# Second attention of a two-layer kernel: TensorE's score and value products in groups of two steps

## The chip, the cores and the metric

The kernel runs on one core of one Trainium2 chip. The metric is the time of one execution in device microseconds (us). Its five engines run their own instruction streams and wait for each other through semaphores: TensorE (PE in the profile, with its weight loads as PEld), VectorE (DVE), ScalarE (ACT), GpSimd (POOL) and SyncE (SP), which here issues the transfers.

## The reference

Two transformer blocks over 4 sequences of 2048 tokens with 256 features. Each has an attention, a feed-forward part and two layer norms. The change is in the attention of the second block, which has 16 heads of 16 features and a causal mask:

```python
q = (x @ Wq.T).reshape(B, S, H, Dh)
k = (x @ Wk.T).reshape(B, S, H, Dh)
v = (x @ Wv.T).reshape(B, S, H, Dh)
q, k = _rope(q, k)
scale = 1.0 / np.sqrt(Dh)
scores = jnp.einsum('bqhd,bkhd->bhqk', q, k) * scale
causal = jnp.triu(jnp.ones((S, S), dtype=bool), k=1)
scores = jnp.where(causal, -jnp.inf, scores)
attn = jax.nn.softmax(scores, axis=-1)
out = jnp.einsum('bhqk,bkhd->bqhd', attn, v).reshape(B, S, H * Dh)
return out @ Wo.T
```

## The kernel before

The program is a row of phases: a setup, the projections of the first block, its attention, a middle phase (rest of the first block and the projections of the second), the second attention (`attend_phase` with `layer == 1`), and a last phase. The change is in the second attention alone; in the profile that is the stretch from 2602 to 3680 us.

**Tiling.** The attention runs over 16 sets (4 sequences by 4 groups of 4 heads). In a set the 2048 queries are 4 groups of 512 columns and the 2048 keys are 16 blocks of 128. A *step* takes one block of 128 keys against 512 queries, for the 4 heads of the set. Blocks on the diagonal, where only part of the queries count, are put together two to a step (384 and 128 columns, or 256 and 256), and such a step is *masked*. That makes 34 steps a set, 544 in all, each of the same amount of work.

**One step in the second attention.**

- `scores(S, pair)`: for two heads TensorE multiplies 128 keys by 512 queries (bf16, 99 rows: q and k are split in parts) into two of PSUM's banks. A step has two pairs, so four score products, each 128x512.
- ScalarE takes the exponential of a pair in one instruction (`prob`, 128x1024, L985), so two a step, 1088 in all.
- In masked steps VectorE clears the masked columns of `prob` (`diagonal`, L1042).
- `weigh(S)`: TensorE multiplies `prob` by the values, in fp32, with 32 columns of the array for each of the four heads, which run side by side. The profile shows it as two groups of four matmul records. They add into one of two banks (6 and 7) until the query group ends; then VectorE transposes and divides (`normalise`, from L1022) and SP stores the result and loads a later group's q, k and v (`load(n + QU)`).

**Buffers.** PSUM has eight banks. Six (three pairs) take the scores. Pair number i = 2S + pair goes to the bank pair i mod 3, so its score products wait until the exponential of pair i - 3 has been taken. `prob` has R = 4 buffers, one a step; the exponential of step S waits for the value products of step S - R.

```python
if layer == 1:
    pr.wait(pe, 2 * S + pair - 3)
bank = QK0 + (h if layer == 0 else 2 * ((2 * S + pair) % 3) + h % 2)
pv.wait(act, S - R)
```

**Order.** Nothing schedules: each engine's stream stands as the loops write it. TensorE's loop for the second attention is, per step S: `scores(S + 1, 0)`, `weigh(S - 2)`, `scores(S + 1, 1)`. In a row that reads: four score products (the second pair of one step, the first of the next), then the value products of one step. LAG = 2 is the distance of the value products. A wait stands on the weight load ahead of the first product that needs it.

Of the kernel before, what the change touches and what calls it, by code (L numbers as in the profile page):

```python
# [267 lines left out]
def project_phase(nc, kn, layer, w, x_d, NB=B):  # L268
# [8 lines left out]
    N, NG = NB * NTB, NB * GB  # L277
    R = 4
    RP = 8 if rope else NTL
# [6 lines left out]
    with ExitStack() as ctx:  # L286
# [17 lines left out]
        parts = ph.sb("parts", [P, RP, 3, TG], BF16)  # L304
        rem = ph.sb("rem", [P, R, TG])
        vs = ph.sb("vs", [P, 2, TT, H, VW])
        if rope:
            xs = ph.sb("xs", [P, GB, TT, D])
            qcos, qsin = (ph.sb(n, [P, R, TG]) for n in ("qcos", "qsin"))
            cos_s, sin_s = ph.sb("cos", [P, T]), ph.sb("sin", [P, T])  # L310
            sqr = ph.sb("sqr", [P, R, TG], BF16)
            nrm = ph.sb("nrm", [P, 2, NG])
# [7 lines left out]
        def tile_of(J):  # L320

            G, j = divmod(J, NTL)
            kind, m = tiles[j]
            return G, G // GB, G % GB, j, kind, m, rows_of[kind], J % R, J % RP

# [80 lines left out]
        def _(act):  # L406
# [28 lines left out]
            for s in range(N + L_HI):  # L435
                if rope and 1 <= s <= N:
                    others(*divmod(s - 1, NTL))
                if s >= L_HI:
# [4 lines left out]
                    if rope:  # L443
                        rot.wait(act, J)
                        hi.done(act.activation(parts[0:n, rp, 0], qcos[0:n, r], ACT.Copy))

                        norm.wait(act, (J - R) // 2)
                        sq.done(act.activation(sqr[:, r], qcos[:, r], ACT.Square))
# [199 lines left out]
def attend_phase(nc, kn, layer, w, after):  # L648
# [4 lines left out]
    steps = even_steps()  # L653
    NST = len(steps)
    ends = [[g for g in range(GB) if max(i for i, (ps_, _) in enumerate(steps) if any(p[0] == g for p in ps_)) == s] for s in range(NST)]
    kept_at = [sum(1 for _, m in steps[:s] if m) for s in range(NST)]
    N_SET = B * NHQ
    N = N_SET * NST
    NG = N_SET * GB
    ND = sum(1 for _, m in steps if m)  # L660
    R = 4
    LAG = 2
    QU, KU = 3, 6
    QK0, E0, O0 = 0, 4, 6
# [31 lines left out]
    with ExitStack() as ctx:  # L696
# [47 lines left out]
        def at(S):  # L744

            it, s = divmod(S, NST)
            return (it, s) + steps[s]
# [104 lines left out]
        def _(pe):  # L852
# [31 lines left out]
            def piece(S, place):  # L884
                if piece_at(S, place):
                    project(*piece_at(S, place))

            def scores(S, pair):
                it, _, pieces, _ = at(S)
                if pieces[0][1] == 0 and pair == 0:  # L890
                    n = it * GB + pieces[0][0]
                    pe.wait_ge(stacks_in[n % QU], (n // QU + 1) * (16 * N_LOAD))
                    if n == 1:
                        pe.wait_ge(ones_in, 16)
                if layer == 1:
                    pr.wait(pe, 2 * S + pair - 3)
                elif pair == 0:
                    th.wait(pe, S - 1)
                for h in (2 * pair, 2 * pair + 1):
                    bank = QK0 + (h if layer == 0 else 2 * ((2 * S + pair) % 3) + h % 2)  # L900
                    for g, kb, q0, col, w in pieces:
                        n, c = it * GB + g, it * GB + kb // CB
                        keys = k_s[c % KU][:, h, (kb % CB) * P:(kb % CB + 1) * P]
                        mm = pe.matmul(ps[:, bank, col:col + w], keys, q_s[n % QU][:, h, q0:q0 + w], start=True, stop=True)  # L904
                if layer == 1 or pair == 1:
                    qk.done(mm)

            def extra(S, h):
                it, _, pieces, masked = at(S)

                sc.wait(pe, S * HQ + h - 2)
                for g, kb, q0, col, w in pieces:
                    n, c = it * GB + g, it * GB + kb // CB
                    mm = pe.matmul(ps[:, E0 + h % 2, col:col + w], g_s[c % KU][:, (kb % CB) * P:(kb % CB + 1) * P], f_s[n % QU][:, h, q0:q0 + w], start=True, stop=not masked)  # L914
                    if masked:
                        mm = pe.matmul(ps[:, E0 + h % 2, col:col + P], kn["identb"][:], kn["mask_kq"][:], start=False, stop=True)  # L916
                ex.done(mm)

            def weigh(S):
                it, s, pieces, masked = at(S)  # L920
                if layer == 0:
                    pr.wait(pe, S)
                elif masked:
                    kept.wait(pe, (it * ND + kept_at[s]) * 2 + 1)
                else:
                    pr.wait(pe, S * 2 + 1)
                for g, kb, q0, col, w in pieces:
                    n, c = it * GB + g, it * GB + kb // CB
                    if kb == 0:

                        o_tr.wait(pe, n - 2)
                        X = it - 1 if g == 0 else it
                        if g in ahead and 0 <= X < NX:

                            bg_ev.wait(pe, X * NU + ahead[g])
                    for h in range(HQ):
                        mm = pe.matmul(ps[VW * h:VW * (h + 1), O0 + n % 2, q0:q0 + w], v_s[c % KU][:, kb % CB, h * VW:(h + 1) * VW], prob[:, S % R, h, col:col + w], start=kb == 0, stop=g in ends[s] and (g, kb) == [p[:2] for p in pieces if p[0] == g][-1])  # L937
                pv.done(mm)

            scores(0, 0)  # L940
            scores(0, 1)
            for S in range(N + LAG):
                if layer == 1 and S + 1 < N:
                    scores(S + 1, 0)
                if S >= LAG:
                    weigh(S - LAG)
                if layer == 0 and S < N:
                    extra(S, 0)
                    extra(S, 1)
                    piece(S, "a")  # L950
                    if S + 1 < N:
                        scores(S + 1, 0)
                if S + 1 < N:
                    scores(S + 1, 1)
                if layer == 0 and S < N:
                    extra(S, 2)
                    extra(S, 3)
                    piece(S, "b")
# [1030 lines left out]
def two_blocks(nc, a, out):  # L1989

    with ExitStack() as ctx:
# [48 lines left out]
        with ExitStack() as stage:  # L2040
            kn["f0"], kn["g0"] = (stage.enter_context(nc.sbuf_tensor(n, shape, BF16)) for n, shape in (("f0", [FROWS + 3, HQ, TG]), ("g0", [FROWS + 3, TG])))
            with ExitStack() as first:
                kn["first"] = {n: first.enter_context(nc.sbuf_tensor(f"first_{n}", shape, F32)) for n, shape in
                               (("wq", [P, DC, D]), ("wk", [P, DC, D]), ("wv", [P, DC, D]), ("w12", [P, DC, NF]), ("xt", [P, GB, DC, TG]))}
                setup_phase(nc, kn, {"tw": a["tw"], "tr": a["L0_attn_transforms"], "kernel0": chunked(a["L0_ffn_kernel"]), "scalars": a["scalars"]}, w0)
                project_phase(nc, kn, 0, w0, None, NB=1)
            row_max_phase(nc, kn, 0, w0)
            attend_phase(nc, kn, 0, w0, (chunked(a["wo0"]), x0))
        middle_phase(nc, kn, {"wo": chunked(a["wo0"]), "a": a["ffn_a_t"], "b": a["L0_ffn_b"], "bias": a["bias"], "wq": chunked(a["wq1"]),
                              "wk": chunked(a["wk1"]), "wv": chunked(a["wv1"]), "cos": a["cos"], "sin": a["sin"]}, x0, kn["x2_d"])  # L2050
        row_max_phase(nc, kn, 1)
        attend_phase(nc, kn, 1, None, (chunked(a["wo1"]), kn["x2_d"]))
        post1_phase(nc, kn, {"wo": chunked(a["wo1"]), "wr": chunked(a["wr1"]), "wk": chunked(a["wkf1"]), "wv": chunked(a["wvf1"]),
                             "mu": a["mu"]}, kn["x2_d"], out)
# [62 lines left out]
```

How the kernel before makes its waits and increments, by code:

```python
def wait(eng, sem, value, passed, apart=False):  # L51
    eng.wait_ge(sem, value)
    if apart or eng.engine in APART:
        eng.sem_inc(passed, 1)
# [46 lines left out]
    def link(self, eng, ins):  # L103
        ins.then_inc(self.sem, 1)
        self.n += 1
        eng.wait_ge(self.sem, self.turn * self.per_turn + self.n)
# [55 lines left out]
        @block.sync  # L162
        def _(sp):
            sp.wait_ge(done, 1)
            with nc.allow_non_contiguous_dma(reason="small table"):
                for d in range(6):
                    sp.dma_start(tr[6 + d:7 + d, :, :], ins["tr"][:, d, :].rearrange("t (o e) -> o e t", o=1)).then_inc(loaded, 16)
# [1 line left out]
            sp.dma_start(w[:], ins["kernel0"]).then_inc(loaded, 16)  # L170
            sp.dma_start(sc[:, 0:4], ins["scalars"]).then_inc(loaded, 16)
            first = kn["first"]
            for gq in range(GB):
                sp.dma_start(first["xt"][:, gq], w_first["xt"][:, :, gq * TG:(gq + 1) * TG]).then_inc(kn["first_x_in"][gq], 16)
                if gq == 0:
                    for name in ("w12", "wq", "wk", "wv"):
                        sp.dma_start(first[name][:], w_first[name]).then_inc(kn["first_w_in"], 16)
            sp.wait_ge(zeroed, 1)
            n = 0
            for part in range(3):
                for half in range(B * H // 32):
                    sp.dma_start(kn["shift_d"][part, half * 32:half * 32 + 32, :], zero[0:32, :]).then_inc(zeroed, 16)
                    n += 16
            sp.wait_ge(zeroed, 1 + n)
```

## Time and profile before

| | us |
|---|---|
| median of 3 runs (3957.8 to 3959.95) | 3957.81 |
| the profiled execution | 3962.9 |
| its span | 3960.8 |
| stretch of the second attention's exponentials | 1075.8 |
| PE busy in that stretch | 1072.01 |
| ACT busy in that stretch | 1054.50 |
| DVE busy in that stretch | 318.11 |

Busy time counts an engine as busy while any record of it is open. A score product's record lasts 0.38 us though the next one starts 0.22 us after it, so a busy PE is not yet a PE at its limit; the distances between starts tell more than the busy shares. The exponentials overlap too: each record lasts 1.02 us, and two may start 0.92 us apart.

### The profile page before, as it was taken

To read this page: it belongs to the slowest core of one execution; us is meant where nothing else is said; L and a number is where in the kernel's file an instruction comes from. 1 tells how busy PE (TensorE), PEld (TensorE's weight loads), DVE (VectorE), ACT (ScalarE), POOL (GpSimd) and SP (SyncE) were. 2 spreads that over 40 slices of the span, in tenths; PEclk is the share of its full clock that TensorE was granted. 3 is DMA by queue.
4 is the path that set the end of the run, shared out by engine and by line. 5 is a ranking of instruction groups with operands and counts; after the bars stand their busy time and mean duration, and the time that the engine had idled before them with its cause. 6 is when DMAs were issued, how large, how long until landed. Compare 5 with 4: busy or idle time off the path is not lost. (4 is left out here: it accounts for less than half of the span.)

```text
span 3960.8 us, 62584 instructions
## 1 busy us (share of the span) xinstructions
PE 3672.6 (93%) x22185; PEld 1463.5 (37%) x22200; DVE 2505.6 (63%) x4392; ACT 3494.6 (88%) x2970; POOL 622.9 (16%) x658
## 2 busy tenths in 40 slices
PE   6799999999999999999998799879999999999898
PEld 2233333333333333323222566522222222222576
DVE  5688888888888888888877476623232323232576
ACT  2799999999999999999999466579999999999566
POOL 3112211221112111200000255500000000000233
PEclk9899999999999999999999899989999999999999
DMA  5322322222322232121111477632222222222331
GB/s 166 108 81 63 90 78 85 63 82 78 93 70 67 85 90 70 57 80 48 56 40 34 149 187 196 152 88 86 61 82 65 77 70 73 74 73 65 105 96 54
DMA packets 274758, 340.52 MB, mean 86 GB/s; under 512 B 40148, under 2 KB 207927, under 8 KB 274173
## 3 DMA queue, kind: packets, MB, share of 16 engines
q1 hardware_dynamic: 274432, 336.38, 29.3%
q8 instruction: 179, 2.93, 0.3%
q14 instruction: 147, 1.20, 0.1%
HBM read 207.97 MB, written 128.25 MB: 85 GB/s over the span
## 5 line engine op out<-in xcount | busy, mean ns | idle before, releaser
L1059 DVE SCALAR_TENSOR_TENSOR att_prob<-att_tanh,alpha,ps 128x512 f32<-128x512 f32 x2176 | 1515.1, 740 | 387.7 <-ACT att_tanh L979 191.2
L979 ACT ACTIVATE att_tanh<-ps,rbeta 128x2048 f32<-128x2048 f32 x544 | 1085.0, 1995 | 66.3 <-PE ps L904 62.3
L985 ACT ACTIVATE att_prob<-ps 128x1024 f32<-128x1024 f32 x1088 | 1054.4, 1021 | 21.3 <-PE ps L904 5.1
L990 ACT ACTIVATE att_prob<-att_prob 128x2048 f32<-128x2048 f32 x544 | 1053.7, 1937 | 11.0 <-DVE att_prob L1059 10.4
L937 PE MATMUL ps<-att_prob,att_v 128*32 128x512 f32 (+3 forms) x8064 | 911.4, 535 | 1.9 <-ACT att_prob L990 1.9
L904 PE MATMUL ps<-att_q,att_k 99*128 99x512 bf16 (+5 forms) x2816 | 624.0, 342 | 12.6 <-ACT att_tanh L979 7.9
L1042 DVE TENSOR_TENSOR att_prob<-att_prob,keep 128x512 f32<-128x512 f32 (+1 forms) x320 | 187.5, 586 | 576.1 <-ACT att_prob L985 575.0
L914 PE MATMUL ps<-att_f,att_g 75*128 75x512 bf16 (+3 forms) x1408 | 423.4, 346 | 43.1 <-DVE att_prob L1059 36.2
L904 PEld LDWEIGHTS ps<-att_q,att_k 96*128 96x128 bf16 (+1 forms) x2816 | 229.4, 97 | 442.8 <-ACT att_prob L985 230.6
L904 PE MATMUL ps<-q,att_k 99*128 99x512 bf16 (+5 forms) x1216 | 292.5, 357 | 6.4 <-ACT att_tanh L979 3.8
L914 PEld LDWEIGHTS ps<-att_f,att_g 75*128 75x128 bf16 x1408 | 125.0, 97 | 440.5 <-DVE att_prob L1059 416.1
L937 PEld LDWEIGHTS ps<-att_prob,att_v 128*32 128x32 f32 x8064 | 174.3, 108 | 290.6 <-issue 114.8
L937 PE MATMUL ps<-att_prob,v 128*32 128x512 f32 (+3 forms) x2176 | 258.8, 555 | 0.0
L1981 POOL TENSOR_SCALAR post_prev<-post_xt,post_om 128x512 f32<-128x512 f32 x64 | 57.0, 907 | 1213.6 <-ACT post_xt L1907 1213.5
L914 PE MATMUL ps<-f,att_g 75*128 75x512 bf16 (+2 forms) x608 | 193.3, 361 | 21.8 <-DVE att_prob L1059 20.1
L916 PE MATMUL ps<-mask_kq,identb 128*128 128x128 bf16 x1024 | 213.4, 221 | 0.0
L1022 DVE STREAM_TRANSPOSE att_ot<-ps 128x512 f32<-128x512 f32 x128 | 91.2, 712 | 179.4 <-PE ps L937 179.4
L904 PEld LDWEIGHTS ps<-q,att_k 96*128 96x128 bf16 (+1 forms) x1216 | 99.5, 97 | 203.9 <-ACT att_prob L985 103.7
L904 PE MATMUL ps<-q,k 96*128 96x512 bf16 (+7 forms) x544 | 124.2, 338 | 43.2 <-ACTq L70 39.5
L904 PE MATMUL ps<-att_q,k 96*128 96x512 bf16 (+1 forms) x544 | 145.9, 384 | 10.6 <-DMA att_v<-v_ones 7.5
L1751 POOL TENSOR_TENSOR mid_x1b<-mid_x,mid_bias 128x256 f32<-128x256 f32 x64 | 44.5, 730 | 615.3 <-ACT mid_x L1333 615.3
L1088 POOL CAST att_parts<-att_raw 128x512 bf16<-128x512 f32 (+1 forms) x72 | 43.8, 609 | 554.1 <-DVE att_raw L1013 307.6
(187 smaller groups left out, 3736.1 us busy)
## 6 DMA issues: line engine op xcount, KB each, us to landing
att_v<-v_ones SPq DMA_DIRECT2D x106, 256.0 KB
att_k<-k_parts SPq DMA_DIRECT2D x106, 192.0 KB
o_t<-att_on SPq DMA_DIRECT2D x512, 32.0 KB, 1.8
v_ones<-mid_vs SPq DMA_DIRECT2D x64, 256.0 KB, 3.3
att_q<-q_parts SPq DMA_DIRECT2D x84, 192.0 KB
att_k<-k_parts SPq DMA_DIRECT2D x106, 128.0 KB
v_ones<-att_vs SPq DMA_DIRECT2D x96, 128.0 KB, 2.7
q_parts<-mid_parts SPq DMA_DIRECT2D x128, 96.0 KB, 1.9
```

The source lines that it names most:

```text
L904: mm = pe.matmul(ps[:, bank, col:col + w], keys, q_s[n % QU][:, h, q0:q0 + w], start=True, stop=True)
L914: mm = pe.matmul(ps[:, E0 + h % 2, col:col + w], g_s[c % KU][:, (kb % CB) * P:(kb % CB + 1) * P], f_s[n % QU][:, h, q0:q0 + w], start=True ...
L916: mm = pe.matmul(ps[:, E0 + h % 2, col:col + P], kn["identb"][:], kn["mask_kq"][:], start=False, stop=True)
L937: mm = pe.matmul(ps[VW * h:VW * (h + 1), O0 + n % 2, q0:q0 + w], v_s[c % KU][:, kb % CB, h * VW:(h + 1) * VW], prob[:, S % R, h, col:col + ...
L979: th.done(act.activation(tanh_s[:, S % 2], ps[:, QK0:QK0 + HQ], ACT.Tanh, scale=kn["rbeta"][:, 0:1]))
L985: pr.done(act.activation(prob[:, S % R, 2 * pair:2 * pair + 2], ps[:, bank:bank + 2], ACT.Exp, scale=float(HD) ** -0.5))
L990: pr.done(act.activation(prob[:, (S - 1) % R], prob[:, (S - 1) % R], ACT.Exp))
L1022: o_tr.done(dve.transpose(ot_s[:, v].rearrange("p b n -> p (b n)"), ps[:, O0 + v]))
L1042: kept.done(dve.tensor_tensor(block, block, kn["keep"][:].unsqueeze(1).unsqueeze(1).to_broadcast([P, 2, len(masked), P]), ALU.min))
L1059: sc.done(dve.scalar_tensor_tensor(prob[:, S % R, h], tanh_s[:, S % 2, h], kn["alpha"][:, 0:1], ps[:, E0 + h % 2], ALU.mult, ALU.add))
L1751: ins = pool.tensor_tensor(x1b[:, t], x1[:, i % 2, t], bias[:], ALU.add)
L1981: cnt.done(pool.tensor_scalar(prev[:, which, c], xt[:, g % 2, c, 0:TG], om[:, which, c:c + 1], 0.0, ALU.mult, ALU.add))
```

## The change

It has two parts, both in the second attention alone. `prob` gets six buffers instead of four. And TensorE's loop takes two steps at a time: the score products of steps S + 1 and S + 2 (eight in a row, four pairs), then the value products of steps S - 2 and S - 1. The number of banks and the rule which pair waits for which stay: pair i still waits for the exponential of pair i - 3. The loop of the first attention is written as before.

```diff
-    R = 4
+    R = 4 if layer == 0 else 6
     LAG = 2
...
             scores(0, 0)
             scores(0, 1)
-            for S in range(N + LAG):
-                if layer == 1 and S + 1 < N:
-                    scores(S + 1, 0)
+            for S in range(0, N + LAG if layer == 1 else 0, 2):
+                for first in (S + 1, S + 2):
+                    if first < N:
+                        scores(first, 0)
+                        scores(first, 1)
+                for due in (S - LAG, S - LAG + 1):
+                    if due >= 0:
+                        weigh(due)
+            for S in range(N + LAG if layer == 0 else 0):
                 if S >= LAG:
                     weigh(S - LAG)
-                if layer == 0 and S < N:
+                if S < N:
                     extra(S, 0)
...
-                if layer == 0 and S < N:
+                if S < N:
                     extra(S, 2)
```

The streams of ACT, DVE, POOL and SP hold the same instructions in the same order in both kernels. Only PE's order changes. Here are the last steps of the second attention on PE, in the kernel before; `q,att_k` are score products, `att_prob,att_v` are value products (four heads, so x4 is one step), and the rows of 128 and 384 columns are a masked step's.

```order
L904 MATMUL ps<-q,att_k 128x512 x4
L937 MATMUL ps<-att_prob,att_v 32x512 x4
L904 MATMUL ps<-q,att_k 128x512 x2
L904 MATMUL ps<-q,att_k 128x128
L904 MATMUL ps<-q,att_k 128x384
L904 MATMUL ps<-q,att_k 128x128
L904 MATMUL ps<-q,att_k 128x384
L937 MATMUL ps<-att_prob,att_v 32x512 x4
```

The same place on PE in the changed kernel:

```order
L904 MATMUL ps<-q,att_k 128x512 x8
L937 MATMUL ps<-att_prob,att_v 32x512 x8
L904 MATMUL ps<-q,att_k 128x128
L904 MATMUL ps<-q,att_k 128x384
L904 MATMUL ps<-q,att_k 128x128
L904 MATMUL ps<-q,att_k 128x384
```

Runs of four score products and one step of value products have become runs of eight and two steps, so PE goes from one kind to the other half as often.

The second place is PE in the middle of a set, around the diagonal of a query group, where value products of a masked step (32 columns by 128 and by 384) stand between scores. Before:

```order
L937 MATMUL ps<-att_prob,att_v 32x512 x4
L904 MATMUL ps<-att_q,att_k 128x512 x4
L937 MATMUL ps<-att_prob,att_v 32x128 x4
L937 MATMUL ps<-att_prob,att_v 32x384 x4
L904 MATMUL ps<-att_q,att_k 128x512 x4
```

And in the changed kernel, where `v` is the first of the buffers of values:

```order
L904 MATMUL ps<-att_q,att_k 128x512 x8
L937 MATMUL ps<-att_prob,v 32x128 x4
L937 MATMUL ps<-att_prob,v 32x384 x4
L937 MATMUL ps<-att_prob,att_v 32x512 x4
L904 MATMUL ps<-att_q,att_k 128x512 x8
```

The masked step's value products now have another step's right behind them, with no score products between.

## Rows read from the trace of the kernel before

**Rows 1.** The page: busy time by engine (share of the span), instructions.

```profile
PE 3672.6 (93%) x22185; PEld 1463.5 (37%) x22200; DVE 2505.6 (63%) x4392; ACT 3494.6 (88%) x2970; POOL 622.9 (16%) x658
```

**Rows 2.** Busy time by stretch: each engine's (instructions), then TensorE's clock, DMA.

```profile
core 0: us, PE busy (x) PEld busy (x) DVE busy (x) ACT busy (x) POOL busy (x), PEclk, DMA share, GB/s
2602.40:3678.20 1075.80, 1072.01 (x7658) 306.16 (x7661) 318.11 (x572) 1054.50 (x1089) 0.00 (x0) 0.99 0.24 72
```

**Rows 3.** Groups by line and form, 2560 to 3680: count, busy, mean ns, idle before.

```profile
L985 ACT ACTIVATE att_prob<-ps 128x1024 f32<-128x1024 f32 x1088 | 1054.4, 1021 | 21.3 <-PE ps L904 5.1
```

**Rows 4.** Timeline of ACT, three exponentials in a row: start us, us.

```profile
3001.07 1.02 ACT L985 ACTIVATE att_prob<-ps 128x1024 f32<-128x1024 f32 x1
3002.11 1.02 ACT L985 ACTIVATE att_prob<-ps 128x1024 f32<-128x1024 f32 x1
3003.03 1.02 ACT L985 ACTIVATE att_prob<-ps 128x1024 f32<-128x1024 f32 x1
```

**Rows 5.** Timeline of PE, one step: four score products, two groups of value products.

```profile
3001.47 0.39 PE L904 MATMUL ps<-att_q,att_k 99*128 99x512 bf16 x1
3001.70 0.38 PE L904 MATMUL ps<-att_q,att_k 99*128 99x512 bf16 x1
3001.91 0.38 PE L904 MATMUL ps<-att_q,att_k 99*128 99x512 bf16 x1
3002.13 0.38 PE L904 MATMUL ps<-att_q,att_k 99*128 99x512 bf16 x1
3002.44 0.64 PE L937 MATMUL ps<-att_prob,att_v 128*32 128x512 f32 x4
3002.89 0.61 PE L937 MATMUL ps<-att_prob,att_v 128*32 128x512 f32 x4
3003.43 0.39 PE L904 MATMUL ps<-att_q,att_k 99*128 99x512 bf16 x1
```

**Rows 6.** Timeline of PE, value products of steps two apart.

```profile
3000.47 1.06 PE L937 MATMUL ps<-att_prob,att_v 128*32 128x512 f32 x8
...
3004.40 1.07 PE L937 MATMUL ps<-att_prob,att_v 128*32 128x512 f32 x8
```

**Rows 7.** Waits from 2700 to 3600, complete: us in total, times, longest us.

```profile
DVE att_prob L1042 <- ACT att_prob L985: 474.7, 253, 16.0
PEld ps L904 <- ACT att_prob L985: 361.2, 458, 0.8
DVE att_ot L1022 <- PE ps L937: 145.9, 40, 3.7
PEld ps L937 <- ACT att_prob L985: 120.4, 284, 0.4
PEld ps L937 <- issue: 56.3, 173, 0.4
```

**Rows 8.** Timeline of PEld at the end: value products of two steps in a row.

```profile
3677.04 0.16 PEld L937 LDWEIGHTS ps<-att_prob,att_v 128*32 128x32 f32 x8 [0.21 <-issue]
3677.50 0.13 PEld L937 LDWEIGHTS ps<-att_prob,att_v 128*32 128x32 f32 x4 [0.30 <-issue]
3677.93 0.13 PEld L937 LDWEIGHTS ps<-att_prob,att_v 128*32 128x32 f32 x4 [0.30 <-issue]
```

**Rows 9.** Timeline, two handovers from ACT to an engine that waits.

```profile
1503.57 1.96 ACT L979 ACTIVATE att_tanh<-ps,rbeta 128x2048 f32<-128x2048 f32 x1
...
1505.58 0.11 PEld L904 LDWEIGHTS ps<-att_q,att_k 96*128 96x128 bf16 x2 [0.67 <-ACT att_tanh L979]
```

```profile
3677.15 1.02 ACT L985 ACTIVATE att_prob<-ps 128x1024 f32<-128x1024 f32 x1
...
3678.21 0.69 DVE L1042 TENSOR_TENSOR att_prob<-att_prob,keep 128x512 f32<-128x512 f32 x1 [0.37 <-ACT att_prob L985]
```

**Rows 10.** Timeline, one group's reload, and PE's products that read it.

```profile
3013.62 0.71 DVE L1022 STREAM_TRANSPOSE att_ot<-ps 128x512 f32<-128x512 f32 x1
...
3014.42 1.84 SPq L595 DMA_DIRECT2D att_k<-k_parts  x3
3016.31 2.86 SPq L595 DMA_DIRECT2D att_q<-q_parts  x3
...
3019.72 0.34 SPq L767 DMA_DIRECT2D att_v<-v_ones  x1
```

```profile
3025.55 0.59 PE L904 MATMUL ps<-att_q,k 99*128 99x512 bf16 x2
```

**Rows 11.** Timeline at the start: a load's last issue, and who waited for it.

```profile
2605.47 0.37 SPq L767 DMA_DIRECT2D att_v<-v_ones  x1
...
2608.83 0.13 PEld L904 LDWEIGHTS ps<-att_q,k 99*128 99x128 bf16 x2 [4.04 <-DMA att_v<-v_ones]
```

**Rows 12.** Busy time by stretch, as rows 2: clock against PE's share.

```profile
1500.00:1600.00 100.00, 94.94 (x587) 34.33 (x585) 81.32 (x129) 98.29 (x55) 14.30 (x17) 1.00 0.27 77
1700.00:1800.00 100.00, 89.46 (x524) 26.93 (x522) 80.61 (x123) 100.00 (x55) 0.00 (x0) 1.00 0.20 59
2560.00:2660.00 100.00, 71.23 (x402) 24.25 (x402) 34.22 (x56) 64.01 (x75) 19.06 (x14) 0.81 0.41 107
```

**Rows 13.** Timeline at the start, at the lower clock: score weights, then value products.

```profile
2603.36 0.26 PEld L904 LDWEIGHTS ps<-q,k 99*128 99x128 bf16 x2 [0.28 <-issue]
2603.78 0.26 PEld L904 LDWEIGHTS ps<-q,k 99*128 99x128 bf16 x2 [0.17 <-issue]
...
2611.50 1.94 PE L937 MATMUL ps<-att_prob,v 128*32 128x512 f32 x8
2613.37 0.40 PE L904 MATMUL ps<-q,k 99*128 99x256 bf16 x1
```

## The prediction, made before the changed kernel ran

> **What bounds the kernel now.** I read the busy table of the page first [rows 1]: PE 93%, ACT 88%, so whole-kernel shares name two candidates. Next I read the stretch that the change touches [rows 2]: of 1075.80 us PE is busy 1072.01 and ACT 1054.50, while DVE with 318.11 has room. Two engines look full, and the shares can't say which sets the pace. The groups by line help a little: 1088 exponentials with 21.3 us idle before them [rows 3].
>
> The distances between starts decide it. The exponentials start at 3001.07, 3002.11 and 3003.03 [rows 4]: one is 1.04 us after the last, the next 0.92. The record lasts 1.02 in both cases, so 0.92 is what ACT does when nothing holds it, and every second exponential starts 0.12 late. What held it is seen beside it: the second score product of its pair starts at 3001.70 and lasts 0.38 [rows 5], so it ends at 3002.08, and the exponential starts 0.03 later. So PE sets the pace, by 0.12 us a step.
>
> PE's step, from its starts [rows 5]: score products at 3001.47, .70, .91 and 3002.13, value products at 3002.44 and 3002.89, the next score product at 3003.43. That is 1.96 to 1.97 us, and two steps are 3004.40 - 3000.47 = 3.93 us [rows 6]. Within a kind the distance is 0.22 for a score product. Value products that follow value products start 0.43 apart (3677.50 to 3677.93) [rows 8]. At the two switches it is more: 0.31 from the last score product to the first value product, 0.54 from the last value group to the next score product, and 0.45 in place of 0.43 for the first value group. So a switch costs about 0.1 us, twice a step.
>
> One row misleads. The list of waits says that PE's weight loads waited 361.2 us for the exponentials [rows 7]. But the load at 3001.47 follows no end of an exponential: one ended near 3001.17 and the next at 3002.09 [rows 4]. ACT is named because the semaphore on that load is its; PE was draining value products. ACT doesn't stand in that list as waiting for value products.
>
> **The change, part by part.**
>
> *The fewer switches, taken alone.* Eight score products and two steps of value products: 0.23 + 6 x 0.216 to the start of the eighth (0.216 is (3002.13 - 3001.70)/2 [rows 5]) = 1.53; + 0.31 to the value products; + 0.45 + 0.43 + 0.43 [rows 5, 8] + 0.54 to the next score product = 3.69 us for two steps, in place of 3.93. ACT's floor for four exponentials is 4 x 0.92 = 3.68 [rows 4]. If nothing else held, two steps would take 3.69.
>
> *The wait that moves.* Call the four pairs of one run p0 to p3. There are three bank pairs. p0, p1 and p2 wait for exponentials of the run before. p3 waits for the exponential of p0, and p0 was made in this same run. Before, a pair's predecessor in its banks was three pairs back with a step of value products between; now the wait stands inside the run, and behind it in PE's queue stand p3 itself, the value products of two steps and the next run. This makes a ring, and I add it up from the start of p0:
> - p0's second product starts 0.23 later and lasts 0.38 [rows 5]: 0.61.
> - Its exponential starts 0.03 after [rows 4, 5]: 0.64. ACT is free by then, see below.
> - The exponential takes 1.02 [rows 4]: 1.66. The overlap of 0.10 between two exponentials is no help, since the consumer is let go at the end of the record: VectorE starts at 3678.21 where an exponential ended at 3678.17 [rows 9].
> - PE's weight load follows. The only row of PE being let go by ACT is in the first attention: tanh ends at 1505.53, the load starts at 1505.58 [rows 9], 0.05. I take it: 1.71.
> - p3's second product 0.23 later: 1.94; the value products 0.31 later: 2.25.
> - Value products of two steps and the way back to p0: 0.45 + 0.43 + 0.43 + 0.54 = 1.85: 4.10.
>
> So two steps take 4.10 us by this ring, against 3.93 before. PE stands still 4.10 - 3.69 = 0.41 us in each. ACT starts p0's exponential at 0.64, and p1 to p3 at 1.56, 2.48 and 3.40, ready for the next run's p0 at 4.32, while that one comes at 4.74. So ACT idles too, 0.42 in four, and the assumption that it is free for p0 holds.
>
> *The sum.* Of the 272 double steps the first has no value products and the last has two pairs; some 270 are whole. 270 x (4.10 - 3.93) = 46 us. Masked steps carry the same columns, and their masks (0.69 us twice) are made on an engine with room. The sum is a difference, so it applies to the profiled time (3962.9 with a span of 3960.8) and to the median alike: 3957.8 + 46 = 4004 us.
>
> *Bounds of the ring.* The trace has no release of these very weight loads by ACT, so that term is bounded: not under 0.03, the shortest handover seen (PE to ACT [rows 4, 5]; to VectorE 0.04 [rows 9]), and not over 0.10, twice the one row of the right pair of engines; I take that row's 0.05. The load itself adds nothing, since the 0.23 to the second product is measured behind a load that came as late. The switches are measured while PE never stops; p3's two products stand ahead of the first and two steps of value products ahead of the second, so a stop before p3 should not change them, but I allow 0.03 either way. So 4.05 to 4.18: +32 to +68 us, 3990 to 4026 at ends that would have to fall together.
>
> *Six buffers.* By themselves nothing: ACT doesn't wait for value products now [rows 3, 7]. They cover the new order: with four, p2's exponential (step S + 2) would wait for the value products of step S - 2, which now start only at 2.25 in the ring, behind p3. With six it waits for step S - 4, made in the run before.
>
> *The queues that are passed.* SP and DVE keep their order, but a query group's end now falls on a double step. A reload starts after VectorE's transposition: 3013.62, last issue at 3019.72 [rows 10], landing up to 3.36 later (2608.83 - 2605.47 [rows 11]), 3023.1. The nearest need is the score product at 3025.55 [rows 10]; 2.5 us are left. In the new order the group's last value products end about 4.2 into a ring and that need comes four rings later, at 16.4; 12.2 us against 3025.55 - 3013.62 = 11.9 now. The cover stays. If it went, each of 16 sets would pay what is missing: 1 us each would be 16 us. The last steps and the start (where PE waits 4.04 us for a load [rows 11]) stay within 1 us.
>
> **A rule weighed.** The rows put a switch at about 0.1 us each [rows 5]. The Trainium skill, page "TensorEngine Tiling (Array Packing)", section Key Properties, says that changing the tiling mode drains TensorE; the value products use 32-column tiles and the score products the whole array, so by that rule alone half the switches are saved and two steps come to the 3.69 above. The trace agrees on the drain, but it leaves out the ring through the banks, which gives 4.10. That rule is the first rival.
>
> **The rivals.**
>
> *Faster: the ring doesn't bind.* If p3 found its banks free, PE's own 3.69 would rule: 270 x 0.24 = 65 us less, 3893 us. It turns at one point: the ring must lose 0.17 to break even and 0.41 to be hidden. For it: the exponentials already start 0.92 apart, so ACT hides a tenth of a microsecond somewhere, and the switches are real. Against it: p0's exponential can't start before p0 is made, and 1.02 of the ring is that single instruction. No row offers 0.17. A half-way case, a ring of 3.93 +- 0.03, would be no change, 3958 us; 0.2% of this kernel, 8 us, is about what a measurement of it can tell from no change.
>
> *Much slower: the clock.* PE would now stop for part of each ring. In records the stop is shorter than 0.41: the product before it starts at 1.09 and its record ends at 1.47, the next is at 1.71, so 0.24 of 4.10 and PE still shows 94% busy. In the first attention PE shows 94.94 and even 89.46 of 100 with the clock at 1.00; at 71.23 the clock was 0.81 [rows 12]. So I expect the upper level of 2.4 GHz. The page "TensorE: Matmul & The Clock Gate" of the Trainium skill, section A second HAM failure mode, says that short idle spells between groups of products, when PSUM banks are cycled, can make the clock swing between its levels; that describes this ring, and it is what makes me keep the case. Its price from rows: at the lower level 512 score columns take 0.43 (2603.78 - 2603.36) and a step of value products 1.87 (2613.37 - 2611.50) [rows 13], so two steps take about 8 x 0.43 + 2 x 1.87 = 7.2 us, 3.1 above the ring. A tenth of the 270 rings at that level would add 84 us: 4088.
>
> *Slower by more: the reloads.* With the 2.5 us of cover gone and 1 us missing a set: 4004 + 16 = 4020. It lies inside the main case's range.
>
> *The change doesn't do what it says.* The order of PE's products is as written, so this can't be.
>
> **How the numbers follow.** The ring with its spread and the reloads: 0.87, time 4004. Hidden ring, 3893: 0.05. About break-even: 0.03. The clock: 0.05. Faster by over 0.2%: 0.05; within: 0.03; slower: 0.92. The range 3988 to 4026 holds the main case with the bounds of its ring and the reloads; the other three cases, 0.13 in all, are left out.
>
> **What would show it.** Right: in the stretch of the exponentials four starts repeat with one gap near 1.34 and three near 0.92; PE's loads for the fourth pair start about 0.05 after an exponential ends; runs of value products stand 4.10 apart; the stretch grows from 1075.8 to about 1122; the clock stays at 1.00. Wrong: equal gaps of 0.92 (the ring hides); a clock under 1.00 in the middle of the stretch; PE waiting for a transfer; ACT waiting for value products in spite of six buffers. A ring of another length with the same pattern would mean that one term, most likely the release or a switch, was mis-sized.

## The result and the profile after

The changed kernel takes 4007.98 us (median of 4 runs, 4007.66 to 4009.72) where the kernel before takes 3958.08 (four runs too): 49.9 us more. The ratio is 1.0125, with a 95% interval of 1.0113 to 1.0137. Forecast were 4004 us and 46 more. All ratios here are of fast executions; of ten with six buffers in the old order, one ran at a granted clock of 0.635 and took 5242.51 us, and it counts in no ratio.

First the page's busy times and, from the busy time by stretch (columns as in [rows 2]), a window over the exponentials, which here run from 2599.4 to 3723.5, and 100 us out of its middle:

```profile
PE 3651.1 (91%) x22200; PEld 1491.4 (37%) x22200; DVE 2500.6 (62%) x4392; ACT 3465.8 (87%) x2970; POOL 622.7 (16%) x658
...
2602.40:3725.00 1122.60, 1051.04 (x7664) 334.16 (x7668) 313.60 (x570) 1023.16 (x1086) 0.00 (x0) 1.00 0.22 69
3000.00:3100.00 100.00, 93.98 (x684) 29.84 (x681) 27.07 (x49) 91.36 (x98) 0.00 (x0) 1.00 0.20 61
```

No engine is full any more: PE shows 94 and ACT 91 of 100, at a clock of 1.00. Before, PE was busy in nearly all of that stretch [rows 2]. Two engines that were both almost full both lose share while the time grows; that suggests that they have begun to wait for each other in turn, and the list of waits shows it.

Five of the nine rows of that list, from 2700 to 3600 us (who, for whom: us in total, times, longest us), beside [rows 7]:

```profile
PEld ps L904 <- ACT att_prob L991: 299.6, 399, 0.8
DVE att_ot L1028 <- PE ps L937: 237.8, 51, 6.5
PEld ps L937 <- issue: 158.4, 475, 0.4
ACT att_prob L991 <- PE ps L904: 75.7, 219, 0.4
PE ps L904 <- ACT att_prob L991: 55.0, 219, 0.3
```

The last two are new: ACT waits for score products 219 times and PE for exponentials 219 times, once in each two steps (900 us / 4.12). That is the ring. ACT isn't listed as waiting for value products, and no transfer is listed. Among the rows left out, value products wait 13 times for VectorE's masks, 0.3 us at most. That lengthens nothing: all the turns of the ring in that stretch last between 4.11 and 4.13 us.

The timeline shows one turn of it (start us, us, engine; a row can merge several instructions, and its shape is then the first one's). PE first:

```profile
3095.03 1.48 PE L904 MATMUL ps<-att_q,att_k 99*128 99x128 bf16 x10
3096.75 0.61 PE L904 MATMUL ps<-att_q,att_k 99*128 99x512 bf16 x2 [0.25 <-ACT att_prob L991]
3097.29 1.93 PE L937 MATMUL ps<-att_prob,att_v 128*32 128x512 f32 x24
3099.15 1.48 PE L904 MATMUL ps<-att_q,att_k 99*128 99x256 bf16 x10
```

Then ACT, over the same turn:

```profile
3095.67 3.77 ACT L991 ACTIVATE att_prob<-ps 128x1024 f32<-128x1024 f32 x4 [0.35 <-PE ps L904]
3099.80 1.94 ACT L991 ACTIVATE att_prob<-ps 128x1024 f32<-128x1024 f32 x2 [0.35 <-PE ps L904]
```

The products of three pairs start at 3095.03 (ten records, since a masked step's products come in two pieces). The exponential of the first starts 0.64 later; it takes 1.02 [rows 4], to 3096.69. The fourth pair starts at 3096.75. The value products of two steps follow 0.54 after it, and the next run 1.86 after that. 3099.15 - 3095.03 = 4.12 us.

### The profile page after: what moved, and what is told of

It reads as the page before. It is cut to its first block and busy times, and to the rows that moved or that the text cites. A ratio compares the mean times of both kernels' runs of the same rounds, so it can differ in the third digit from the quotient of the medians.

```text
span 4005.6 us, 62599 instructions
## 1 busy us (share of the span) xinstructions
PE 3651.1 (91%) x22200; PEld 1491.4 (37%) x22200; DVE 2500.6 (62%) x4392; ACT 3465.8 (87%) x2970; POOL 622.7 (16%) x658
## 5 line engine op out<-in xcount | busy, mean ns | idle before, releaser
L991 ACT ACTIVATE att_prob<-ps 128x1024 f32<-128x1024 f32 x1088 | 1026.1, 1030 | 98.0 <-PE ps L904 97.9
L937 PE MATMUL ps<-att_prob,att_v 128*32 128x512 f32 (+3 forms) x8064 | 871.6, 533 | 1.9 <-ACT att_prob L996 1.9
L937 PEld LDWEIGHTS ps<-att_prob,att_v 128*32 128x32 f32 x8064 | 196.1, 109 | 324.5 <-issue 212.3
L937 PE MATMUL ps<-att_prob,v 128*32 128x512 f32 (+3 forms) x2176 | 249.2, 551 | 0.0
L914 PEld LDWEIGHTS ps<-f,att_g 75*128 75x128 bf16 x608 | 53.2, 97 | 206.9 <-DVE att_prob L1065 196.6
```

What stands on the lines that cost most here:

```text
L991: pr.done(act.activation(prob[:, S % R, 2 * pair:2 * pair + 2], ps[:, bank:bank + 2], ACT.Exp, scale=float(HD) ** -0.5))
```

## The experiments

The theory is the ring: the fourth pair of a run needs the banks of the first pair of the same run, so PE waits for an exponential that it made possible only 0.6 us before, with the value products of two steps queued behind that wait. The rivals are that buffers, long runs of one kind, later ends of query groups, or ACT's total work make the difference.

### Six buffers with the old order

```diff
-    R = 4
+    R = 4 if layer == 0 else 6
```

> The order of before with six buffers of probabilities in place of four. Ring theory: the buffers are free by themselves, 3958 us, within 0.2% of before. Rival (the buffers' place or number costs something): part of the 50 us that the change costs shows here, 3965 or more.

3958.57 us against 3958.56, ratio 0.9998 (0.9988 to 1.0008). The buffers alone change nothing.

### The new order with four buffers

```diff
-    R = 4 if layer == 0 else 6
+    R = 4
```

> The new order with four buffers. Ring theory: the exponential of the third pair now waits for the first value products, which start 0.54 us after the fourth pair. The ring is then 0.54 + 0.45 + 0.59 + 0.04 to that exponential, 0.92 + 0.92 to the next run's first, 1.02 and 0.05 to the next fourth pair: 4.53 us for two steps in place of 3.93, 270 x 0.60 = 162 us more than before, 4120 us. Rival (the slowdown is not about who waits for whom): 4008 as the changed kernel.

4146.73 us, ratio 1.0475 (1.0458 to 1.0493). It goes the forecast way and further: 188 us over before where 162 were expected. The timeline of that kernel shows the longer ring:

```profile
3063.72 0.60 PE L904 MATMUL ps<-att_q,att_k 99*128 99x512 bf16 x2 [0.31 <-ACT att_prob L991]
3064.26 1.93 PE L937 MATMUL ps<-att_prob,att_v 128*32 128x512 f32 x16
...
3065.45 3.77 ACT L991 ACTIVATE att_prob<-ps 128x1024 f32<-128x1024 f32 x4 [0.87 <-PE ps L937]
...
3068.36 0.39 PE L904 MATMUL ps<-att_q,att_k 99*128 99x512 bf16 x1 [0.31 <-ACT att_prob L991]
```

The fourth pair is 4.64 us behind the last one, where 4.53 was expected. Nearly all of the difference is in one term: the exponential starts 1.19 after the first value products, not 1.08. So the handover from value products to ACT took more than the 0.04 that I gave it. The trace has its parts, record by record: the last of the step's value products ends at 3065.32. ACT has an instruction of its own for this wait, ahead of the exponential; its record starts 0.07 later, at 3065.39, and lasts 0.02, and the exponential starts 0.05 after that. Together this is 0.13 us (0.15 from the end of the second group's first record, as the sum counted). The wait for score products sits on the exponential itself, and that handover is 0.03 [rows 4, 5]. So the longer handover goes with the separate wait; no run moves the wait to show that it is the cause. What is shown: the buffers are part of what makes the new order bearable, and they are worth 139 us there and nothing in the old one.

### The fourth pair between the value products

```diff
-                for first in (S + 1, S + 2):
-                    if first < N:
-                        scores(first, 0)
-                        scores(first, 1)
-                for due in (S - LAG, S - LAG + 1):
-                    if due >= 0:
-                        weigh(due)
+                if S + 1 < N:
+                    scores(S + 1, 0)
+                    scores(S + 1, 1)
+                if S + 2 < N:
+                    scores(S + 2, 0)
+                if S - LAG >= 0:
+                    weigh(S - LAG)
+                if S + 2 < N:
+                    scores(S + 2, 1)
+                if S - LAG + 1 >= 0:
+                    weigh(S - LAG + 1)
```

> The changed kernel, but the fourth pair of score products stands between the two steps of value products. Ring theory: no pair waits for an exponential of its own run now, and there are as many switches as before: 1.09 + 0.31 + 0.99 + 0.23 + 0.31 + 0.99 = 3.92 us for two steps, 3955 us, within 0.2% of before. Rival (score products in one long run, or a query group that ends later, are what costs): stays above 3970.

3958.06 us, ratio 1.0000 (0.9990 to 1.0009). One edit, and the whole loss is gone, though the saved switches are given up again; runs of three pairs stayed. Its PE timeline:

```profile
3060.73 1.47 PE L904 MATMUL ps<-q,att_k 99*128 99x512 bf16 x6
3062.13 1.06 PE L937 MATMUL ps<-att_prob,att_v 128*32 128x512 f32 x8
3063.13 0.61 PE L904 MATMUL ps<-q,att_k 99*128 99x512 bf16 x2
3063.66 1.07 PE L937 MATMUL ps<-att_prob,att_v 128*32 128x512 f32 x8
3064.66 1.47 PE L904 MATMUL ps<-q,att_k 99*128 99x512 bf16 x6
```

3064.66 - 3060.73 = 3.93 us, as before, with as many switches as before and no wait of PE on the fourth pair.

### One exponential halved: in the ring, beside it, and in the old order

Three kernels shorten one exponential in four to 256 of its 512 columns. The other half is left out, and its probabilities keep old values, so these kernels only show where time goes. They say which exponential matters.

```diff
-                            pr.done(act.activation(prob[:, S % R, 2 * pair:2 * pair + 2], ps[:, bank:bank + 2], ACT.Exp, scale=float(HD) ** -0.5))
+                            cols = slice(0, TG // 2) if S >= 8 and S % 2 == 1 and pair == 0 else slice(0, TG)
+                            pr.done(act.activation(prob[:, S % R, 2 * pair:2 * pair + 2, cols], ps[:, bank:bank + 2, cols], ACT.Exp, scale=float(HD) ** -0.5))
```

With `pair == 0` it is the first of the run, on which the fourth pair waits:

> The changed kernel, with the exponential of the first pair of each run taken over 256 of 512 columns (the other columns of its probabilities keep old values, from step 8 on). It shortens by 512 x 0.895 ns = 0.46 us, the slope between the 128x1024 and 128x2048 exponentials. Ring theory: the ring falls from 4.12 to 3.66 and PE's own 3.69 rules, 270 x 0.24 = 65 us less than before, 3893 us. Rival (the slowdown lies elsewhere): nearly nothing, 4008.

3898.47 us, ratio 0.9842 (0.9826 to 0.9859): 110 us less than the changed kernel, where 3893 was expected. The timelines of PE and of ACT:

```profile
3059.70 1.90 PE L904 MATMUL ps<-q,att_k 99*128 99x512 bf16 x8
3061.53 1.92 PE L937 MATMUL ps<-att_prob,att_v 128*32 128x512 f32 x16
3063.39 1.90 PE L904 MATMUL ps<-q,att_k 99*128 99x512 bf16 x8
```

```profile
3060.34 3.35 ACT L992 ACTIVATE att_prob<-ps 128x512 f32<-128x512 f32 x4 [0.35 <-PE ps L904]
3064.03 3.34 ACT L992 ACTIVATE att_prob<-ps 128x512 f32<-128x512 f32 x4 [0.34 <-PE ps L904]
```

Eight score products now run without a stop and two steps take 3.69 us, the sum for PE alone. The exponential became 0.42 us shorter, not 0.46, so the ring is some 3.70, level with PE. So the ring costs the changed kernel about 110 us, and its fewer switches pay back some 60 of them, as the last of these three kernels shows.

With `pair == 1`, the second of the run, ACT is spared the same work outside the ring:

> The changed kernel, with the exponential of the second pair of each run taken over 256 of 512 columns (the rest keeps old values, from step 8 on). As much work is taken from ACT as in the run with the first one halved, but this exponential is not in the ring. Ring theory: 4008 us, unchanged. Rival (ACT's total work is what counts): 270 x up to 0.43 us less, below 3930.

4008.87 us, ratio 1.0118 (1.0101 to 1.0135), the time of the changed kernel. ACT's timeline shows where the saving went:

```profile
3061.87 3.35 ACT L992 ACTIVATE att_prob<-ps 128x1024 f32<-128x1024 f32 x4 [0.77 <-PE ps L904]
3065.99 1.02 ACT L992 ACTIVATE att_prob<-ps 128x1024 f32<-128x1024 f32 x1 [0.77 <-PE ps L904]
```

ACT's idle time before each run grew from 0.35 to 0.77 us and the distance is still 4.12. The same 0.42 us taken from the same engine is worth 110 us in one place and nothing in the other.

The old order with the first exponential halved is the base for the switches:

> The kernel before with the same exponential halved (first pair of odd steps, from step 8 on; the rest keeps old values). PE sets the pace there, so both theories say 3958 us, within 0.2%. Beside the changed kernel with the same exponential halved it measures what half of the switches are worth alone: 65 us by the rows.

3958.83 us, ratio 0.9998 (0.9988 to 1.0007): ACT doesn't set the pace of the kernel before. And 3958.83 - 3898.47 = 60.4 us is what the fewer switches are worth once the ring is out of the way: 0.11 us for each of 544. ACT's exponentials in the two traces, this one first (count, ns min/median/max, first and last start), give a little more:

```profile
L986 ACT ACTIVATE att_prob<-ps x1088: 590/1024/1030, 2600.1 to 3673.9; 128x1024 f32<-128x1024 f32 x92, 128x512 f32<-128x512 f32 x90
L992 ACT ACTIVATE att_prob<-ps x1088: 597/1025/1067, 2598.8 to 3607.3; 128x1024 f32<-128x1024 f32 x92, 128x512 f32<-128x512 f32 x90
```

1073.8 - 1008.5 = 65.3 us, or 0.12 a switch.

### Runs of three pairs, whole steps of value products

```diff
-            for S in range(0, N + LAG if layer == 1 else 0, 2):
-                for first in (S + 1, S + 2):
-                    if first < N:
-                        scores(first, 0)
-                        scores(first, 1)
-                for due in (S - LAG, S - LAG + 1):
-                    if due >= 0:
+            due = 0
+            for run in range((2 * N - 2) // 3 if layer == 1 else 0):
+                for p in range(3 * run + 2, 3 * run + 5):
+                    scores(p // 2, p % 2)
+                if run >= 2:
+                    for _ in range(2 - run % 2):
                         weigh(due)
+                        due += 1
+            while layer == 1 and due < N:
+                weigh(due)
+                due += 1
```

> Runs of three pairs, followed by value products of two steps and of one in turn. Four switches in three steps in place of six, and no pair waits for its own run's exponential. Switches alone: 1.40 + 1.85 + 1.40 + 0.99 = 5.64 us for three steps in place of 5.90, 181 x 0.26 = 47 us less, 3911. Ring theory: while two steps of value products run ACT has only three exponentials, and the third pair of the next run waits for the third exponential of the one before: 0.64 + 1.84 + 1.02 + 0.05 = 3.55, + 0.54 + 1.85 = 5.94 us for three steps, 181 x 0.04 = 7 us more than before, 3965.

3967.76 us, ratio 1.0022 (1.0012 to 1.0031). A third of the switches is gone and the kernel is a little slower, as the ring's sum says (3965), and not 3911. PE's timeline has the step that pays for it:

```profile
3060.91 1.47 PE L904 MATMUL ps<-q,att_k 99*128 99x512 bf16 x6
3062.31 1.07 PE L937 MATMUL ps<-att_prob,v 128*32 128x512 f32 x8
3063.31 1.76 PE L904 MATMUL ps<-q,att_k 99*128 99x512 bf16 x6
3065.00 1.92 PE L937 MATMUL ps<-att_prob,att_v 128*32 128x512 f32 x16
3066.86 1.47 PE L904 MATMUL ps<-q,att_k 99*128 99x512 bf16 x6
```

Every second run of six products lasts 1.76 in place of 1.47: its third pair waits for an exponential that came late, since ACT had run dry during the two steps of value products before.

### Runs of three pairs, one and a half steps of value products

The run length that three bank pairs can carry is three pairs. To keep the portions even, the value products of a step are split into two halves of 256 query columns. The main pieces of the edit, parts in between left out:

```diff
...
+            for run in range((2 * N - 2) // 3 if layer == 1 else 0):
+                for p in range(3 * run + 2, 3 * run + 5):
+                    scores(p // 2, p % 2)
+                if run >= 2:
+                    for v in range(3 * run - 6, 3 * run - 3):
+                        weigh(v // 2, v % 2)
...
-            def weigh(S):
+            def weigh(S, half=None):
...
+                    start = kb == 0 and half != 1
+                    prob_end = col + w
+                    if half is not None:
+                        lo, hi = max(col, half * (TG // 2)), min(col + w, (half + 1) * (TG // 2))
+                        if lo >= hi:
+                            continue
+                        q0, col, w = q0 + lo - col, lo, hi - lo
...
```

> Runs of three pairs, each followed by value products of one and a half steps (a step's value products are split in two halves of 256 query columns), six buffers. Two switches in one and a half steps in place of three. Ring theory: the third pair waits for the third exponential of the run before, ready at 3.55 us, and comes at 3.69, so nothing binds but PE: 1.09 + 0.31 + 1.29 + 0.02 + 0.11 = 2.82 us for 1.5 steps in place of 2.95, over ACT's 2.76. 362 x 0.13 = 47 us less than before, 3911 us. If splitting the value products costs as much as a switch, 3958.

3926.34 us, ratio 0.9910 (0.9894 to 0.9927): faster than both kernels, by 34 us against before (3960.30 beside it), where 47 was expected. PE's timeline, and the waits for transfers from 2700 to 3600 us:

```profile
3063.63 1.48 PE L904 MATMUL ps<-att_q,att_k 99*128 99x256 bf16 x10
3065.04 1.51 PE L946 MATMUL ps<-att_prob,att_v 128*32 128x128 f32 x32
3066.48 1.47 PE L904 MATMUL ps<-att_q,att_k 99*128 99x512 bf16 x6
```

```profile
PEld ps L904 <- DMA att_v<-v_ones: 6.0, 5, 2.1
PEld ps L904 <- DMA v<-v_ones: 1.8, 3, 1.0
```

Of the missing 13 us about half is the run. This one takes 3066.48 - 3063.63 = 2.85 us where 2.82 was expected; in the middle of the stretch of the kernel with more buffers below, where no reload is late, the mean is 2.84: 0.02 x 362 = 7 us. The rest is a cover that is gone. In this faster kernel PE's weight loads wait for reloads eight times, 1 us each on average (part of which they would have stood idle anyway), the mishap that the prediction had priced for the changed kernel.

Two edits go at the reloads. More buffers, so that a reload is issued a query group earlier:

```diff
-    QU, KU = 3, 6
+    QU, KU = (3, 6) if layer == 0 else (4, 7)
```

> The kernel with runs of three pairs and value products of one and a half steps, with four buffers of queries and seven of keys and values in place of three and six, so that a reload is issued one query group earlier. That kernel took 3926 us; its trace shows eight waits of PE for reloads between 2700 and 3600 us, some 7.8 us in its weight loads. If the reloads cost that time they go: 3918. If the run length of PE hides them: 3926.

3921.66 us, ratio 0.9898 (0.9881 to 0.9914), where 3918 was expected; its list of waits has no transfer in that stretch. Or value products half a step earlier, so that a group ends sooner:

```diff
...
-                if run >= 2:
-                    for v in range(3 * run - 6, 3 * run - 3):
+                if run >= 1:
+                    for v in range(max(3 * run - 5, 0), 3 * run - 2):
...
```

> The kernel with runs of three pairs and value products of one and a half steps, with the value products half a step earlier. A query group ends 0.95 us earlier, so reloads are issued that much earlier: most of the waits for reloads (1 to 2 us each at eight places) go, 3920. If the masks of VectorE then come too late, the value products wait for them and it is 3926 or more.

3920.30 us, ratio 0.9900 (0.9884 to 0.9917), where 3920 was expected; one wait for a transfer is left:

```profile
PEld ps L904 <- DMA v<-v_ones: 0.4, 1, 0.4
```

The waits are all but gone in both traces. From the first exponential's start to the last one's it is 1037.9 us without either edit, 1032.1 with more buffers and 1033.3 with the shorter lag, so the late reloads had cost some 5 to 6 us of the stretch. The medians are 5 and 6 us lower too (8 and 6 were expected), but the three intervals overlap, so the gain in the whole time isn't settled by these runs. Some 39 to 40 us under the kernel before (3960.58 beside these two) is the best that was found.

## Why the prediction was right

**What set the pace.** PE, with ACT 0.12 us a step from being the bound. Halving an exponential in the old order changed nothing, which shows it.

**The switches.** Forecast 3.69 us for two steps without the ring; 3.69 in the trace of the kernel with the first exponential halved. In time 65 us were expected; 60 came in the medians and 65.3 in the two traces.

**The ring.** Its terms against the trace of the changed kernel: first pair to its exponential 0.64 (0.64), the exponential 1.02 (1.02), release of the fourth pair 0.05 (0.06), to the value products 0.54 (0.54), two steps of them and the way back 1.85 (1.86). Sum 4.10, measured 4.12. Between 2700 and 3600 us the mean of a turn is 4.118, and two steps took 3.936 before, where the forecast had 3.93: 270 x 0.182 = 49 us in place of 46, which is most of the way to the 49.9 measured. The release, taken from a single row of the first attention, was good to 0.01.

**The pattern.** The forecast of the gaps was a long one near 1.34 and three near 0.92; ACT's idle time of 0.35 before each run puts the long one at 1.39 and the others at about 0.91. The stretch was to grow to 1122; ACT's exponentials (first and last start) spread over 1123.1 us:

```profile
L991 ACT ACTIVATE att_prob<-ps x1088: 1018/1024/1072, 2599.4 to 3722.5; 128x1024 f32<-128x1024 f32 x182
```

The span grew by less than the median did (4005.6 - 3960.8 = 44.8) because in this execution the second attention begins 3 us earlier than in the profiled one of before. The two kernels are alike up to there, and over all the traces that start lies anywhere between 2597.6 and 2602.9.

**Six buffers.** Nothing by themselves, and needed by the new order: both shown.

**The reloads.** The cover of 2.5 us held in the changed kernel: its list has no transfer. It does not hold in a kernel that is 80 us faster.

**The rivals.** The ring wasn't hidden in this order: it hid when the exponential in it was shortened. The clock stayed at 1.00 in a stretch where PE stops for 0.25 us, by its records, in every 4.12. It did so too with four buffers, where PE is busy 87 of 100:

```profile
3000.00:3100.00 100.00, 87.09 (x625) 24.01 (x618) 27.82 (x51) 81.28 (x87) 0.00 (x0) 1.00 0.24 73
```

The swing of the clock that the Trainium skill's page "TensorE: Matmul & The Clock Gate", section "A second HAM failure mode: psum-queue depth-cycling", ties to short idle spells while PSUM banks are cycled didn't appear here. The page "TensorEngine Tiling (Array Packing)" of the Trainium skill, section Key Properties, says that a change of tiling mode drains TensorE. The trace agrees so far: at a switch the next record starts 0.07 us before the last one ends, within a kind 0.16 to 0.19 [rows 5] (the ends of these records are modelled by the profiler). The runs put 0.11 to 0.12 us on each switch. But the two kinds differ in their data type and rows as well, and no run separates these from the mode.

**What wasn't right.** In the forecast two small sizes: the ring (4.12, not 4.10) and, with it, the long gap between exponentials (1.39, not 1.34). The lower end of its range, 3988, lies 2 us under the 3990 that its own terms give. In the expectations: the handover from value products to ACT (0.13 to 0.15, not 0.04), the exponential's shortening (0.42, not 0.46), and the runs of three pairs with halves (2.84, not 2.82, and the reloads not thought of).

## What to carry to other kernels

When a producer's instructions are put in longer runs, count the buffers between it and its consumer first: if a run is longer than the number of free buffers, its last item waits for the consumer of its own first, with everything queued behind it. That costs time wherever the resulting ring is longer than the producer's own work; it cost nothing here once the ring was down to 3.70. Add up such a ring from the distances between starts, since busy shares of 100% and 98% say neither that an engine sets the pace nor that it waits. And cut the run to the buffers (here three pairs and one and a half steps) rather than give up the gain.

## What the runs showed of the hardware

A switch of TensorE between bf16 products over the whole array and fp32 products over 32-column tiles cost 0.11 to 0.12 us, both by the starts (two steps take 3.94 us with four switches, 3.69 with two) and by the difference of two kernels (60.4 us by the medians, 65.3 by the traces, for 544). What time saved in an instruction was worth depended on its place: 0.42 us less per two steps of the same ScalarE work was worth 110 us or nothing. I had not expected the different handovers into ScalarE: 0.03 us from a score product to an exponential whose own wait it is, 0.13 from the last value product by a wait ahead of the exponential. In an unbroken row of exponentials the starts came 0.90 us apart and the ends 0.92, so that each record was longer than the last (1.018, 1.034, 1.046 us in the changed kernel).
